# Second edge stage of a graph network: three group buffers, and the chain of maxima begun with the group

**Profiler page.** How to read it: one execution, slowest core, us unless ns; L and a number is a source line. 1 busy time by engine, 2 the same in 40 slices (tenths; PEclk the granted TensorE clock), 3 DMA queues, 4 the chain that set the end, 5 groups by cost and what they waited for, 6 DMA issues and landing times. The chain is left out here.

```text
span 1665.7 us, 33090 instructions
## 1 busy us (share of the span) xinstructions
PE 1422.0 (85%) x8320; PEld 1006.4 (60%) x8321; DVE 1112.4 (67%) x2026; ACT 872.6 (52%) x2149; POOL 798.4 (48%) x809
## 2 busy tenths in 40 slices
PE   4979999999999999869997899948888888888872
PEld 2447777676767777625664788836555555555551
DVE  4359999999999999843334322227666666666667
ACT  1357777777777777601122122265655565555522
POOL 0146666666666666500001000067767767766633
PEclk9989999999999999989999999958777777877776
DMA  3347676666666666671000234333333333333451
GB/s 138 103 136 198 191 199 186 195 190 196 186 199 187 202 186 198 148 269 46 0 1 0 78 131 156 131 113 100 99 89 96 88 87 92 95 90 89 88 48 62
DMA packets 156186, 211.78 MB, mean 127 GB/s; under 512 B 65444, under 2 KB 116840, under 8 KB 155368
## 3 DMA queue, kind: packets, MB, share of 16 engines
q0 software_dynamic: 45056, 139.90, 30.9%
q1 hardware_dynamic: 107672, 64.97, 13.3%
q10 hardware_dynamic: 3408, 6.29, 1.0%
HBM read 181.66 MB, written 29.43 MB: 127 GB/s over the span
## 5 line engine op out<-in xcount | busy, mean ns | idle before, releaser
L632 POOL DMA_INDIRECT G<-A_table,ixr x352 | 392.2, 1114 | 203.0 <-DVE hb L674 96.1
L1220 POOL DMA_INDIRECT G<-L_table,ixr x352 | 358.5, 1019 | 149.0 <-issue 85.5
L1485 PE MATMUL pw<-G,ohf 128*128 128x264 f32 x704 | 296.5, 531 | 66.0 <-DVE G L1261 64.3
L770 PE MATMUL pz<-w1e,ep 128*128 128x512 f32 x704 | 236.0, 417 | 8.5 <-DVE G L666 7.8
L666 DVE TENSOR_TENSOR G<-pz,G 128x1024 f32<-128x1024 f32 x176 | 215.0, 1222 | 30.6 <-PE pz L772 19.3
L772 PE MATMUL pz<-B,ohT 128*128 x704 | 220.6, 395 | 0.0
L1485 PEld LDWEIGHTS pw<-G,ohf 128*128 128x128 f32 x704 | 145.4, 250 | 110.5 <-DVE G L1261 49.6
L784 PE MATMUL pp<-hb,oh 128*128 128x512 f32 x616 | 174.0, 404 | 31.4 <-DVE hb L674 31.3
L674 DVE SCALAR_TENSOR_TENSOR hb<-G,hb 128x1024 fp32r<-128x1024 f32 x154 | 188.0, 1221 | 2.0
L729 ACT ACTIVATE hb<-G 128x1024 fp32r<-128x1024 f32 x154 | 161.1, 1046 | 3.3 <-DVE G L666 3.3
L784 PEld LDWEIGHTS pp<-hb,oh 128*128 128x128 f32 x616 | 110.3, 188 | 80.3 <-DVE hb L674 39.2
(11 more groups left out here) (210 smaller groups left out, 2041.4 us busy)
## 6 DMA issues: line engine op xcount, KB each, us to landing
ef<-in_efT SPq DMA_DIRECT2D x178, 128.0 KB, 3.5
L_table<-row SPq DMA_DIRECT2D x20, 1056.0 KB, 4.6
G<-A_table,ixr POOLq DMA_INDIRECT x352, 4.0
G<-L_table,ixr POOLq DMA_INDIRECT x352, 2.8
A_table<-Ab ACTq DMA_DIRECT2D x20, 256.0 KB, 2.0
meta_b<-in_meta SPq DMA_DIRECT2D x184, 4.0 KB
xT<-in_xT SPq DMA_DIRECT2D x1, 2560.0 KB
xTs<-in_xT SPq DMA_DIRECT2D x1, 2560.0 KB, 15.1
```

The lines of the kernel that those rows point to most:

```text
L632: pool.indirect_dma_start(G[:, j % GR, :], None, A_dram, bass.IndirectOffsetOnAxis(ap=ixr[:, j:j + 1], axis=0)).then_inc(g_in[j % GR], 16)
L770: mm(z, ep[:, j // CE % 2, j % CE * P:(j % CE + 1) * P], m.w1e[:, w, :], start=(w == 0), stop=False)
L1220: pool.indirect_dma_start(G[:, b, j, :], None, T_dram, bass.IndirectOffsetOnAxis(ap=ixr[:, b, j:j + 1], axis=0)).then_inc(g_in[b][j], 16)
L1485: last = mm(pw[:, j // 2 % 2, 0:ROW], ohf[:, 1 - b, j, :], G[:, 1 - b, j, :], start=(j % 2 == 0), stop=(j % 2 == 1))
```

**Starting point.**

| what | value |
|---|---|
| time, median of 3 (lowest to highest) | 1667.39 us (1666.26 to 1667.48) |
| the profiled execution: its time, and its span | 1667.47 us, 1665.7 us |
| busy share of the span: TensorE, VectorE, ScalarE, GpSimd | 85%, 67%, 52%, 48% |
| the page's group L1220 (gathers of the second stage), 352 of them | 358.5 us busy, 1019 ns each |
| the page's group L1485 (message matmuls), 704 of them | 296.5 us busy, 531 ns each |

**Reference program.**

```python
h_all = einsum('nf,rof->rno', x, W).reshape(r, n, h, d)
h_src, h_dst = h_all[edge_type, src], h_all[edge_type, dst]
scores = einsum('ehd,hd->eh', h_src, attn_src) + einsum('ehd,hd->eh', h_dst, attn_dst)
scores = where(scores > 0, scores, 0.2 * scores)
amax = maximum(segment_max(scores, dst), 0.0)
w = exp(scores - amax[dst])
w = w / (segment_sum(w, dst) + 1e-12)[dst]
out = segment_sum(h_src * w[..., None], dst)
```

**Patch.** G, the gather indices, oh and ohT get three group buffers, and a gather of group n waits for the messages of group n - 3. The gathers share one semaphore per two tiles. ohf becomes a ring of 8 tiles. The target scores of a group (TensorE's products, VectorE's masks and sums over types) are made in the body of the group ahead, the first two one-hot blocks of a group two bodies ahead. The chain begins at j = 0 and its subtraction stands at j = 12; the capped weights and the first messages of a group are made at j = 15 of its own body. The rest of the chain keeps its distances in j. The loop is unrolled by three, and the order of ScalarE's work is new.

```diff
-            G = sb(ctx, "G1", [P, 2, GU, ROW])
+            G = sb(ctx, "G1", [P, 3, GU, ROW])
-            ohf = sb(ctx, "ohf", [P, 2, GU, P])
-            ohT = sb(ctx, "ohT1", [P, 2, GU, P], BF16)
+            ohf = sb(ctx, "ohf", [P, 8, P])
+            ohT = sb(ctx, "ohT1", [P, 3, GU, P], BF16)
...
-                                pool.wait_ge(s["summed"], (n - 2) * (GU // 2) + j // 2 + 1)
+                                pool.wait_ge(s["summed"], (n - 3) * (GU // 2) + j // 2 + 1)
...
 # VectorE
                         if prev:
                             load_tiles(dve, regs, n - 1)
                         for j in range(GU):
-                            if prev and j == 0:
-                                largest_weight()
-                                messages(0)
+                            if now and j == 0:
+                                scores()
+                            if nxt and j in (10, 11, 13, 15):
+                                target_scores(n + 1, (0, 2, 1, 3)[(10, 11, 13, 15).index(j)])
                             if prev and j % CH == CH - 1 and j + 1 < GU:
-                                messages((j + 1) // CH)
+                                messages((j + 1) // CH, pb)
                             if prev and j and j % 2 == 0:
                                 accumulate(j - 2)
                             if now:
-                                if 1 <= j <= 4:
-                                    target_scores((0, 2, 1, 3)[j - 1])
-                                if j == SCO:
-                                    scores()
-                                if j == SCO + 2:
+                                if j == 2:
                                     step_max()
...
+                                if j == 12:
+                                    dve.wait_ge(s["edge_max"], n + 1)
+                                    dve.tensor_tensor(w8[:, 0, :], sc[:, 0, :], pm[:, 2, :], ALU.subtract).then_inc(s["less_max"], 1)
+                            if now and j == 15:
+                                largest_weight()
+                                messages(0, b)
                         if prev:
                             accumulate(GU - 2)
-                        if now:
-                            dve.wait_ge(s["edge_max"], n + 1)
-                            dve.tensor_tensor(w8[:, 0, :], sc[:, 0, :], pm[:, 2, :], ALU.subtract).then_inc(s["less_max"], 1)
...
 # ScalarE
+                        if prev:
+                            widen(1, n - 1, pb)
                         if nxt:
-                            distances(0)
...
+                            distances(2, n + 1)
+                            turned(0, n + 1, nb)
                         if now:
                             copy(dT[:, :], pq[:, 1, :], s["scores_turned"], s["targets_copied"])
-                            widen(2)
                         if nxt:
-                            one_hots(2)
+                            one_hots(2, n + 1, nb)
+                            distances(3, n + 1)
                         if now:
                             copy(rl[:, 0, :], pm[:, 0, :], s["step_max_turned"], s["step_max_0"])
                         if nxt:
-                            distances(3)
+                            one_hots(3, n + 1, nb)
...
+                        if prev:
+                            widen(3, n - 1, pb)
+                        if nxt2:
+                            distances(0, n + 2)
+                        if now:
                             copy(w8[:, 1, :], w8[:, 0, :], s["less_max"], s["weights"], ACT.Exp)
+                        if nxt2:
+                            one_hots(0, n + 2, pb)
+                            distances(1, n + 2)
+                            one_hots(1, n + 2, pb)
+                        if nxt:
+                            spread(n + 1)
+                        if now:
+                            widen(0, n, b)
...
 # TensorE
                         for j in range(GU):
-                            if nxt and j >= 3:
-                                turn(j - 3)
                             if prev:
                                 messages(j)
-                            if now and j in (1, 2):
-                                for k in (0, 1):
-                                    target_scores(n, b, 2 + 2 * j + k)
+                            if nxt and j in (0, 1, 5, 7):
+                                for i in range(4):
+                                    turn((0, 1, 5, 7).index(j) * 4 + i)
+                            if nxt and j in (4, 5, 11, 12):
+                                for i in range(2):
+                                    target_scores(n + 1, nb, (4, 5, 11, 12).index(j) * 2 + i)
                             if now:
-                                if j == SCO + 1:
+                                if j == 0:
                                     turn_scores()
-                                if j == SCO + 3:
+                                if j == 2:
                                     turn_max()
-                                if j == SCO + 6:
+                                if j == 6:
                                     node_max()
-                                if j == SCO + 10:
+                                if j == 10:
                                     edge_max()
-                            if nxt and j >= GU - 4:
-                                target_scores(n + 1, 1 - b, j - (GU - 4))
```

More of the change, by code:

```diff
@@ L1137, in gnn_kernel @@
         with ExitStack() as ctx:
-            G = sb(ctx, "G1", [P, 2, GU, ROW])
-            ixr = sb(ctx, "ixr1", [P, 2, GU], U32)
-            oh = sb(ctx, "oh1", [P, 2, GU, P], BF16)
-            ohf = sb(ctx, "ohf", [P, 2, GU, P])
-            ohT = sb(ctx, "ohT1", [P, 2, GU, P], BF16)
+            G = sb(ctx, "G1", [P, 3, GU, ROW])
+            ixr = sb(ctx, "ixr1", [P, 3, GU], U32)
+            oh = sb(ctx, "oh1", [P, 3, GU, P], BF16)
+            ohf = sb(ctx, "ohf", [P, 8, P])
+            ohT = sb(ctx, "ohT1", [P, 3, GU, P], BF16)
             sd8 = sb(ctx, "sd8", [P, GU, R * H])
@@ L1152, in gnn_kernel @@
             mb = sb(ctx, "mb", [P, H, GU + 1])
-            fw = sb(ctx, "fw", [P, 2, H, GU + 1])
+            fw = sb(ctx, "fw", [P, 3, H, GU + 1])
             bw = sb(ctx, "bw", [P, H, GU + 1])
@@ L1174, in gnn_kernel @@
                 "dve_steps")}
-            g_in = [[gather_sem(f"g1_in{b}_{j}") for j in range(GU)] for b in range(2)]
+            g_in = [[gather_sem(f"g1_in{b}_{j}") for j in range(GU // 2)] for b in range(3)]
             set1 = sem(ctx, "set1")
             CH = 2
-            SCO = 5
             def wait_count(eng, sm, v):
@@ L1187, in over_groups, with step @@
             def over_groups(eng, body):
[L1190 to L1201, removed]
+                def step(n, u):
+                    body(n, n % 3, u, 1 <= n <= GROUPS, 0 <= n < GROUPS, 0 <= n + 1 < GROUPS, 0 <= n + 2 < GROUPS)
+                for n in range(-2, 3):
+                    step(n, n // 3)
+                with eng.Fori(1, GROUPS // 3 - 1) as i:
+                    for c in range(3):
+                        body(i * 3 + c, c, i, True, True, True, True)
+                for n in range(3 * (GROUPS // 3 - 1), GROUPS + 1):
+                    step(n, n // 3)
             with nc.Block() as block:
@@ L1209, in gather @@
                         if not first:
-                            for j in range(GU):
-                                pool.wait_ge(g_in[b][j], u * 16)
+                            for j in range(GU // 2):
+                                pool.wait_ge(g_in[b][j], u * 32)
                         pool.sem_inc(s["gate_1"], 1)
@@ L1221, in gather @@
                                                     bass.IndirectOffsetOnAxis(ap=ixr[:, b, j:j + 1], axis=0)
[L1222 to L1230, removed]
+                                                    ).then_inc(g_in[b][j // 2], 16)
+                    for n in range(3):
+                        gather(n, n, 0)
+                    with pool.Fori(1, GROUPS // 3) as i:
+                        for c in range(3):
+                            gather(i * 3 + c, c, i)
+                    for n in range(3 * (GROUPS // 3), GROUPS):
+                        gather(n, n % 3, n // 3)
                 @block.vector
@@ L1240, in _, with body @@
                     K = 8
-                    def body(n, b, u, prev, now, nxt):
-                        c = [3]
+                    def body(n, b, u, prev, now, nxt, nxt2):
+                        group = n
+                        c = [5] if not isinstance(n, int) or n >= 0 else [11]
+                        pb, nb = (b + 2) % 3, (b + 1) % 3
                         def do(ins):
@@ L1247, in do, with messages @@
                             ins.then_inc(s["dve_steps"], 1)
-                            dve.wait_ge(s["dve_steps"], n * K + c[0])
```

(109 more changed lines are left out.)

1 line of the change is left out of this document (added).

**Effect.** Run time went up by 4.2%.

The changed kernel took 1737.35 us (median of 4 runs, 1734.18 to 1741.18) against 1666.83 us before: ratio 1.0425, 95% interval 1.0403 to 1.0447. It is 70.5 us slower, where 46 us less was forecast.

The account below looks back on a forecast made before the run. The end of the chain of maxima was taken to set the period: 2.71 + 0.8 - 1.4 = 2.1 us a group, by 22 groups 46 us, 1667 - 46 = 1621 us, with 1596 to 1657 for 8 times in 10.

Parts of the forecast that it names:

- TensorE's 2.71 us wait at the end of the chain: Second edge stage: TensorE idles 2.71 us a group before the next messages; claimed to set the period and mostly go.
- scores at the boundary and the bulk copy together cost 1.4 us: Group boundary: scores behind last accumulate and register loads, one-hots' 1.01 us copy ahead of step_max's; charged 1.4 us a group.
- 0.8 us of slow matmuls: First messages after TensorE's wait run at the lower clock; about 0.8 us a group was to go with it.
- The way to the other side that the forecast named: ScalarE's order and late scores stall TensorE 4 us a group, clock low: 1.3 us more, about 1696 us; slower 0.14.
- a floor of 20.2 us: GpSimd's busy plus issue time per group, once three buffers end its wait for freed rows; about 1590 us.

**Why the forecast fell on the wrong side.**

The main cause of the 70.5 us is the order of ScalarE's work at the group's head: a 1.02 us copy of turned one-hots, itself waiting for TensorE, stands ahead of the 0.27 us copy of the targets that the chain of maxima waits for. With those two exchanged and nothing else the kernel took 1692.26 instead of 1737.35 us, 45 us less. The Trainium skill, page "TensorE: Matmul & The Clock Gate", section "Architectural detail: the array is 16× 32×32, not 1× 128×128", says that "ACT/DVE are strict FIFO"; the trace agrees, with the turned targets of one group ready at 1406.02 us and fetched at 1407.65 us, behind that bulk copy. Most of what the exchange gave came through TensorE's clock: of the 53.5 us between the two profiled executions, over 21 groups, 45.5 us are TensorE's busy time for the same 4062 matmuls, at a granted clock of 0.83 instead of 0.69, and 8 us are its idle time.

**That TensorE's 2.71 us wait at the end of the chain set the period, and most of it would go.** Half right. TensorE's wait for messages fell from 3.0 to 1.5 us a group. The first messages of a group were made early, but the wait did not vanish: 1.07 us stood before them in one group of the changed kernel. That this wait set the period no run shows.

**That scores at the boundary and the bulk copy together cost 1.4 us.** This is the step that failed first. Standing before the turning of the scores and before that of the maxima rose from 0.44 to 2.79 us a group, 2.35 us more. The forecast had named both causes, but sized them too small. At the head of the group, between the turning of the scores and that of the maxima, TensorE has only two tiles' messages and four turnings beside the chain (1.3 us of work in one group), so the late copy of the targets became a stand of TensorE of 1.89 us there.

**That 0.8 us of slow matmuls would go with the wait.** Wrong in sign, and the largest miss: 0.8 us a group was to be gained, and 2.2 us were lost. Where one long stand of 2.71 us had been, one group now shows 1.07 us before the first messages, 0.90 us before the turning of the scores and 1.89 us before that of the maxima, within 7 us, and the granted clock between 1200 and 1600 us fell from 0.79 to 0.71; the same matmuls then took 2.2 us a group more. The way to the other side that the forecast named, a stalled TensorE with its clock kept low, is what happened, and was given 29 us instead of 70. The Trainium skill, page "TensorE: Matmul & The Clock Gate", section "A second HAM failure mode: psum-queue depth-cycling", describes another kernel, in which frequent short idle gaps between groups of matmuls make the clock swing between its levels; the trace agrees in that the clock swung between 0.50 and 1.00 here, with no stand of TensorE over 1.9 us between 1200 and 1600 us. That the clock carries part of the loss was shown by adding unread matmuls, 3.5 us of TensorE's time in each group: the kernel got 19 us faster (1717.97 us), and the work that was there before took 44 us less over 21 groups, at a clock of 0.83. Which of the stands lowers the clock was not isolated: with the two copies exchanged, stands of 0.9 to 1.3 us remained in each group, and the clock was 0.83.

**That a third buffer frees GpSimd and leaves a floor of 20.2 us.** The floor was never reached. GpSimd's wait for TensorE rose from 56.2 to 98.5 us in 400 us. With the copies exchanged and both of the moves told next it was 28.6 us, and a group still took 23.8 us, against 23.7 us before the change: gathers did not bound the stage before, nor after.

**The rest.** Moving VectorE's register loads from ahead of the scores to behind the second messages, on top of the exchanged copies, gave 12 us more by the medians (1679.81 us). Moving the second bulk copy behind the node maxima gave nothing that can be told from noise (1688.59 us against 1692.26; with both moves 1677.12 us). About 10 us of the loss, 0.6% over the kernel before, stay open. In that last kernel TensorE waits 45.6 us in 400 for messages, near the 50.4 us before the change. So the wait that the change was expected to remove is spread over the group rather than gone: 1.27, 0.58 and 0.90 us ahead of three pairs in one group, where before one stand was 2.71 us. What sets it was not isolated by a run, and neither the third buffers nor the rings nor the unrolled loop were put back alone.

**What to carry to other kernels.**

When a chain of small steps over several engines is moved, write down for each engine what stands ahead of each link in its program order, above all bulk copies that wait for a third engine; exchanging two lines of ScalarE's order was worth 45 us here. A chain can start early only where its partners have other work: price a delay at full length where the engine that waits has little beside it. Compare the granted clock of the stage as well as the idle time, as the one does not tell the other: with TensorE idle for 5.3 us a group the clock was 0.69 in the changed kernel, with 5.7 us it was 0.78 (the chain two tiles later), and with 4.9 us it was 0.83 (the two copies exchanged).

**What was not expected of the hardware.**

The granted clock stayed at half for some 20 us of the changed kernel (1411.6 to 1432.0 us) while the records show TensorE busy for 19.33 us of it. It had fallen after 10 us at the full level in which TensorE was busy for 5.35 us and no stand was longer than 1.89 us. Unread work in the waits brought time back: 12 matmuls a group, 3.5 us of TensorE's time, made the kernel 19 us faster. Sixteen register loads on VectorE show as 17.2 us of idle time in 400 us, about 1 us a group, under "issue", in the kernel with the two copies exchanged; with the loads moved, 1.2 us were left.
